# Batch 3's queries, keys and values all through the PV bank, in the third group of chunks

## The diff under test

Batch 3's queries move from bank 6 to bank 7. Its transposes go behind the second group's ninth chunk (S8) instead of the eighth (S7). Queries, keys and values stand behind S0, S3 and S6 of the third group; they stood behind S9 of the second, and S0 and S3 of the third. The wait for the queries' evacuation ahead of the third group moves to the keys, the two warming matmuls are left out, ScalarE evacuates the queries after the first exponential and the keys after the second group's maxima, and VectorE evacuates the values ahead of its ninth chunk instead of its sixth.

```diff
...
         even_ps = [PS[:, n, :].rearrange("p (k c) -> p k c", c=C) for n in (1, 2)]
 
         q_ps, k_ps, v_ps = (([PS[:, n, :]] * (B - 2) + [PS[:, m, :]] * 2) for n, m in ((2, 6), (1, 4), (2, 5)))
-        k_ps[B - 1], v_ps[B - 1] = PS[:, 7, :], PS[:, 7, :]
+        q_ps[B - 1], k_ps[B - 1], v_ps[B - 1] = PS[:, 7, :], PS[:, 7, :], PS[:, 7, :]
         tq_ps = [PS[:, 0, :]] * (B - 2) + [PS[:, 5, :], PS[:, 7, :]]
         ring_ps = PS[:, 0:4, :]
         e_ps = PS[:, 4:7, :]
...
                     max_rows(0, 0)
                 if s >= 1:
                     x_transposed(ln(1, s - 1), tq_ps[s - 1], xT_qkv[:, :], v_done, s - 1)
-                    qk(s - 1, (0, 1) if s < B else (0,))
+                    if s < B:
+                        qk(s - 1)
 
             def y_out(b, j):
 
...
                         elif at and not (step is y_out and at[1] % 2 == 0):
                             step(*at, *args)
             exps(0, 0, range(0, 1))
-            qk(B - 1, (1,))
+            qk(B - 1, (0,))
             exps(0, 0, range(1, 4))
             max_rows(0, 1)
+            qk(B - 1, (1,))
             exps(0, 0, range(4, 10))
             attention(0, [3])
             attention(1)
...
                 if b == B - 2:
                     pe.wait_ge(gelu_done, HB * B)
                 elif b == B - 1:
-                    pe.wait_ge(v_ok, b)
+                    pe.wait_ge(qk_evac, 4 * b + 2)
                 pe.matmul(k_ps[b], wqk_by_dim[:, C:2 * C], xT_qkv[:, :]).then_inc(qk_done, 1)
 
             def v(b):
...
             down(0, B - 1, (2,))
             attention(0, [1], {(1, "S1"): lambda: down(0, B - 1, (3,)), (1, "S2"): lambda: transposes(1, B - 2),
                                (1, "S3"): lambda: q(B - 2), (1, "S4"): lambda: k(B - 2), (1, "S5"): lambda: v(B - 2),
-                               (1, "S7"): lambda: transposes(1, B - 1), (1, "S9"): lambda: q(B - 1)})
-
-            pe.wait_ge(qk_evac, 4 * (B - 1) + 2)
+                               (1, "S8"): lambda: transposes(1, B - 1)})
+
             pe.wait_ge(v_ok, B - 1)
-            attention(0, [2], {(2, "S0"): lambda: k(B - 1), (2, "S3"): lambda: v(B - 1),
-                               (2, "S9"): lambda: warm(7, True)})
+            attention(0, [2], {(2, "S0"): lambda: q(B - 1), (2, "S3"): lambda: k(B - 1), (2, "S6"): lambda: v(B - 1)})
             pe.wait_ge(v_ok, B)
             attention(0, [3])
             attention(1)
...
                     v_rows(B - 2)
                 maxima(0, 1, c)
             for c in range(S_CHUNKS):
-                if c == 5:
+                if c == 8:
                     v_rows(B - 1)
                 maxima(0, 2, c)
             attention(0, [3])
```

## The computation

```python
x = x + 0.5 * ffn(layernorm(x), W1, b1, W2, b2, scale)     # 128 -> 512 -> 128, gelu
x = x + attn(layernorm(x), w_attn, b_attn, w_proj, b_proj)
x = x + 0.5 * ffn(layernorm(x), W1, b1, W2, b2, scale)
# attn:
q, k, v = split(x @ w_attn + b_attn)                        # 16 heads of 8
a = softmax(where(causal, q @ k.T / sqrt(8), -inf))
y = (a @ v) @ w_proj + b_proj
```

## The kernel as it stood

| what | value |
|---|---|
| median of 3 runs | 226.02 us |
| profiled execution, its own time | 225.41 us |
| profiled execution, span of the trace | 223.7 us |
| TensorE matmuls busy | 201.9 us (90%) |
| VectorE (DVE) busy | 187.8 us (84%) |
| ScalarE (ACT) busy | 146.3 us (65%) |
| GpSimd (POOL) busy | 110.6 us (49%) |
| chain that ended last | PE 56%, DVE 18%, issue 10%, ACT 5%, POOL 4%, DMA 3% |

### One profiled run, no edit

One profiled execution on the slowest core, in us unless ns is written; L12 is line 12 of the kernel. 1 busy time (PEld: TensorE's weight loads), 2 busy tenths in 40 slices (PEclk: granted clock), 3 DMA queues, 4 the chain that ended last, 5 costly groups with the idle time before them and its releaser, 6 DMA issues.

```text
span 223.7 us, 5944 instructions
## 1 busy us (share of the span) xinstructions
PE 201.9 (90%) x1755; PEld 104.8 (47%) x1755; DVE 187.8 (84%) x770; ACT 146.3 (65%) x264; POOL 110.6 (49%) x217
## 2 busy tenths in 40 slices
PE   4899999999966989999989899899899899999993
PEld 1568757546413233424333344333333345489763
DVE  4599969879978999999999989999989957838511
ACT  2262562540578788879879789789789896931440
POOL 3445301182395686686537547645657768303000
PEclk9999999999999799999999999999999999999999
DMA  5623039645044223362202202210200050023311
GB/s 179 185 79 98 17 111 299 187 139 206 0 146 146 70 75 126 110 197 73 63 14 75 74 7 73 71 56 23 67 1 2 3 176 17 1 98 80 108 50 47
DMA packets 20899, 19.86 MB, mean 89 GB/s; under 512 B 2062, under 2 KB 19852, under 8 KB 20876
## 3 DMA queue, kind: packets, MB, share of 16 engines
q1 hardware_dynamic: 20048, 19.04, 27.2%
q10 hardware_dynamic: 828, 0.53, 0.8%
HBM read 12.00 MB, written 7.37 MB: 87 GB/s over the span
## 4 chain that ended last, share of the span: by engine, by line
PE 56%; DVE 18%; issue 10%; ACT 5%; POOL 4%; DMA 3%; DVEq 1%; ACTq 1%; POOLq 0%
PE PS L927 11%; PE PS L905 11%; PE PS L1036 9%; DVE PS L1315 8%; PE PS L978 7%; DVE nmax L1315 6%; PE PS L1002 4%; PE PS L893 3%; DMA scale_bc<-in_L_ffn_scale 3%; PE PS L1063 2%; PE PS L941 2%; PE PS L1020 2%; PE PS L958 1%; ACT qf L739 1%; PE PS L1053 1%
## 5 line engine op out<-in xcount | busy, mean ns | idle before, releaser
L1315 DVE CUSTOM_DVE_ANT_0 PS<-PS,causal 128x512 f32<-128x512 f32 (+3 forms) x256 | 116.1, 528 | 6.7 <-PE PS L978 6.5
L749 ACT ACTIVATE PT<-PS 128x512 f32<-128x512 f32 x160 | 86.3, 593 | 8.8 <-PE PS L1002 7.3
L619 POOL TENSOR_SCALAR_AFFINE_SELECT PT<-PT 128x512 f32<-128x512 f32 x64 | 39.6, 641 | 32.6 <-ACT PT L749 32.3
L978 PE MATMUL PS<-kb,qb 48*128 48x512 bf16 (+3 forms) x256 | 52.1, 303 | 4.0 <-DVE nmax L1315 2.0
L1036 PE MATMUL PS<-PT,v_st 128*32 128x256 f32 (+2 forms) x640 | 50.7, 393 | 2.9 <-ACT yT_raw L787 2.2
L1002 PE MATMUL PS<-qb,kb 51*128 51x128 bf16 (+3 forms) x256 | 51.4, 303 | 0.3 <-ACT PT L749 0.2
L978 PEld LDWEIGHTS PS<-kb,qb 48*128 48x128 bf16 x256 | 17.7, 94 | 40.2 <-DVE nmax L1315 21.1
L1315 DVE DVE_READ_ACCUMULATOR2_ANT nmax<- 128x1 f32 x256 | 36.4, 142 | 0.0
L927 PEld LDWEIGHTS PS<-w2e,hT 128*128 128x128 f32 x256 | 30.2, 192 | 2.2 <-issue 2.1
L927 PE MATMUL PS<-w2e,hT 128*128 128x128 f32 x256 | 31.2, 276 | 0.0
L532 POOL TENSOR_TENSOR rstd<-var_eps,mhalf 128x4 f32<-128x4 f32 x12 | 12.3, 1026 | 35.0 <-DVE var_eps L1196 31.9
(11 more groups left out here) (106 smaller groups left out, 206.9 us busy)
## 6 DMA issues: line engine op xcount, KB each, us to landing
even_bc<-even_rows SPq DMA_DIRECT2D x7, 512.0 KB, 3.7
qb<-q_rows SPq DMA_DIRECT2D x32, 96.0 KB, 2.3
kb<-k_rows SPq DMA_DIRECT2D x32, 96.0 KB, 2.3
q_rows<-qp SPq DMA_DIRECT2D x4, 384.0 KB, 2.8
k_rows<-kp SPq DMA_DIRECT2D x4, 384.0 KB, 2.6
x_sb<-in_L_attn_x SPq DMA_DIRECT2D x4, 256.0 KB, 5.6
q_rows<-qp SPq DMA_DIRECT2D x4, 256.0 KB, 3.0
k_rows<-kp SPq DMA_DIRECT2D x4, 256.0 KB, 2.9
```

The source lines that it names most:

```text
L619: pool.affine_select(out=part, in_=part, compare_op=ALU.is_ge, fill=0.0, base=0, pattern=[[0, 4], [1, P]], channel_multiplier=-1).then_inc ...
L749: act.activation(PT[:, j % 2, c * 512:(c + 1) * 512], e_bank(j, c), ACT.Exp).then_inc(exp_done, 1)
L978: return pe.matmul(dst, rows_of(qb, hh, j, ROWS)[:, i * P:w], rows_of(kb, hh, j, ROWS)[:, 0:w])
L1315: return dve.tensor_tensor_reduce(out=src, in0=src, in1=causal[:, T - src.shape[1]:T], scale=-1.0, scalar=-NEG, op0=ALU.add, op1=ALU.min, ...
```

## Measured

New time over old: 0.9945, so faster.

| what | before | after |
|---|---|---|
| median of 20 runs | 226.73 us (225.18 to 228.81) | 225.73 us (224.27 to 226.46) |
| ratio, 95% interval | | 0.9945 (0.9919 to 0.9972) |
| profiled execution, its own time | 225.41 us | 225.99 us |
| profiled execution, span of the trace | 223.7 us | 224.2 us |
| ScalarE's copy of batch 2's transposed rows starts (last point ahead of the change) | 55.39 us | 57.07 us |

A forecast was written before the change was run, and what follows sets the result against it. VectorE's row maxima over score chunks, fed by TensorE, which waits on ScalarE, were taken to set the kernel's middle. Closing 1.33 us less a new 0.7 us gap takes about 0.6 us off 226.0: 225.4 us, range 224.0 to 226.7.

The forecast's parts named there:

- handed on to the end: Batch 0, second to fourth group: VectorE is busy throughout the 4 us afterwards, so time it loses there reaches the kernel's end.
- VectorE's first two gaps in the third group: VectorE's idle 0.82 and 0.51 us at the third group's start, 1.33 us together, should close.
- the gap of 1.04 us where the keys take their turn: Third group: VectorE's 1.04 us wait around the key turn stays, as keys now wait for queries to leave the same bank.
- The new gap ahead of the eighth chunk: Third group: values waiting for keys cost VectorE an estimated 0.7 us, less than their 1.16 us because finished chunks cover part.
- The reason given for the closed gaps: Third group: queries in the PV bank free the first chunk; table load and first exponential precede the queries' evacuation; 1.33 us closes.
- the low clock near the two warming matmuls: TensorE's mean granted clock is 0.57 in that stretch, but VectorE is busy throughout, so it should count little.
- the removal of the warming matmuls: Dropping the two warming matmuls should count little, since VectorE is busy throughout that stretch; no size given.
- The way to be slower: Three serial evacuations of one bank delay the values, fourth group starts about 1.4 us later, clock stays low: 227.5 us.

## Looking back

### Why the prediction was right in direction and range, and half the size

The main cause of the gain: between the second and the fourth group of batch 0 VectorE, which takes the row maxima, waits 0.85 + 0.57 = 1.42 us for the chunks of scores that TensorE makes; it waited 0.82 + 0.51 + 1.04 = 2.37 us. That is 0.95 us of the 1.18 us by which the traces differ from the last point ahead of the change, where ScalarE starts to copy batch 2's transposed rows, to the end. It waits less because ScalarE loads the exponential's table (1.28 us) and takes the first exponential ahead of the evacuation of batch 3's queries instead of behind it. In eight traces of seven kernels the time from batch 2's copy to the end, less VectorE's waits from there to the end of batch 1's first group, is nearly one number:

| kernel | to the end, us | VectorE's waits there, us | difference |
|---|---|---|---|
| before | 168.31 | 2.37 | 165.94 |
| before, second trace | 170.06 | 3.96 | 166.10 |
| before, queries in bank 7 alone | 168.09 | 2.49 | 165.60 |
| before, warming matmuls left out | 169.63 | 3.59 | 166.04 |
| changed | 167.13 | 1.42 | 165.71 |
| changed, warming matmuls put back | 167.18 | 1.43 | 165.75 |
| changed, queries' evacuation back ahead of the table load | 172.61 | 6.91 | 165.70 |
| the same, with the query matmul back ahead of the third group | 169.41 | 3.51 | 165.90 |

Times to the end differ by 5.5 us, the last column by 0.5 us. To within that 0.5 us, what a version changed showed at the end through VectorE's waits in this one stretch.

Point by point:

- That what VectorE loses between the second and fourth group "is handed on to the end" held, to within 0.5 us: the table shows it over all eight traces.
- That VectorE's first two gaps in the third group, 0.82 + 0.51 us, would close held; no wait is left before the first four chunks. That the gap of 1.04 us where the keys take their turn would stay was nearly so, 0.85 us. The new gap ahead of the eighth chunk, put at 0.7 us, was 0.57 us. Together these three give 2.37 - 1.42 = 0.95 us where 1.33 - 0.7, about 0.6 us, was forecast: two sizes, 0.2 and 0.1 us off, both on the same side.
- The reason given for the closed gaps, that the queries leave the exponentials' bank and the table load and the first exponential go ahead, is right only with its second half. With the queries in the PV bank alone the kernel took 225.51 us against 225.96 us (ratio 0.9991, 0.9952 to 1.0029): the wait only moved behind the first chunk, 2.49 us in all. With the queries' evacuation alone put back ahead of the table load, the changed kernel took 230.51 us, slower by 1.8% than the kernel before, but with the clock low for 10.2 us of its trace, so this isn't the order's price by itself. With the query matmul also put back ahead of the third group, the clock was at its full level through that group, and VectorE waited 1.72 + 0.57 = 2.29 us there, near the 2.37 us of before. That the free bank is needed for this order follows from the program, since the third transposed chunk uses the queries' old bank; it wasn't run.
- The step that failed is that the low clock near the two warming matmuls was put at next to nothing, because VectorE is busy throughout that stretch. It was read from one trace, in which the clock of 0.57 cost about 0.2 to 0.3 us: 168.31 us to the end, against 168.09 us with the queries in bank 7 and no low clock, where VectorE's waits were 0.12 us longer. In a second trace of the kernel before the low stretch lasted 6.8 instead of 3.4 us, TensorE lost its lead, VectorE waited another 0.71 + 0.55 + 0.33 us, and the end came 1.75 us later. The changed kernel's trace, and the one with the warming matmuls put back, have the clock at 1.00 there.
- What the low clock adds to the gain is known only as a remainder. In the executions whose granted clock reads 1.0 over the whole record, the kernel before took 225.04 to 225.27 us (5 of the 40 beside the experiments), and the changed one 224.27 to 224.53 us (8 of 20; a ninth reads 1.0 at 225.70 us): 0.7 to 0.8 us apart. At that clock the versions without the new order on ScalarE took about as long as the kernel before: 225.20, 225.28 and 225.41 us with the queries in bank 7 alone, and 225.12 us (at 0.999) with keys and values late but the query turn and the table load as before. So with the clock at its full level the change is worth 0.7 to 0.8 us, and what those versions lack of it is the new order. The ratio over all executions is worth 1.25 us. The other 0.5 us goes with the executions at a lower clock, and its cause stays open. The long low stretch of the kernel before can be a part of it. So can the low stretch at 9.9 to 13.3 us, ahead of the change, if it fell into more executions of one kernel than of the other; only traces show where the clock was low.
- That the removal of the warming matmuls "should count little" held for this change: put back, they moved the time from batch 2's copy to the end by 0.05 us. For the kernel before it is open. Without them it took 228.61 us against 225.96 us, 1.0% slower by the ratio; but in its trace 1.68 us had been lost before the edit, to a low clock at 9.2 to 12.6 us, and from batch 2's copy to the end it took 169.63 us, between the 168.31 and 170.06 us of the two traces with them. The clock was low for 6.8 us there, so leaving the matmuls out does not keep it up. Which of the other parts of the change does was not isolated. Later turns aren't enough: with keys and values late but the table load as before, the clock fell at 75.9 us as well.
- The time itself, forecast at 225.4 us and measured at 225.73 us, came out nearer than its parts, and that is luck. The forecast started from 226.02 us, the median of 3 executions, where 20 gave 226.73 us, 0.7 us more; and it took off 0.6 us where the medians differ by 1.00 us. The two errors run against each other.
- The way to be slower, that three evacuations of one bank in a row push the values back until the fourth group waits for them, did not happen in the changed kernel: VectorE took the values at 73.52 us and went through the remaining chunks without a wait.

The Trainium skill's page "TensorE: Matmul & The Clock Gate", in its Part 1 on the clock gate, says that the gate has just two levels, and that the number of matmuls that run at the lower one at a kernel's start varies from run to run. The traces agree on the levels: whole microseconds within the low stretches read 0.50 and outside them 1.00. In the middle of the kernel the low stretch varied too: two executions of the same kernel had 3.4 and 6.8 us of it.

### What to carry to other kernels

When two engines hand a bank back and forth, freeing the bank can just move the wait to the next instruction in line, as it did here, unless the work that the wait was really for (here a table load and one exponential) also moves ahead; look at what the next four instructions need before counting a wait as removed. A stretch of low TensorE clock in one trace is a sample, not a price: here the same kernel paid 0.2 to 0.3 us in one execution and about 1.8 us more in another. And two traces are compared from the last point ahead of the change, not from the start, when something random happens earlier.

### What the hardware showed that was not expected

- The low stretch in the middle does not hang on the two matmuls whose result nobody uses: the trace of the kernel before without them has it from 74.1 to 80.9 us, and a trace with them from 73.3 to 80.1 us, 6.8 us each. In the changed kernel neither trace, with or without them, has it.
- In both kernels' first 14 us the programs are the same, yet the trace after the change has TensorE at 0.5 of its clock from 9.9 to 13.3 us and the trace before does not; this came to 1.68 us. From 8 to 10 us TensorE was busy for 1.18 us in the trace after the change and for 1.28 us in the trace before.
- The switch to the exponential's table cost its 1.28 us and no more: in the kernel before with only the queries' bank changed, the evacuation ahead of the load ends at 64.79 us, the load runs from 64.81 to 66.09 us and the first exponential starts at 66.10 us. The Trainium skill's page "ScalarE: Activation LUTs", section "What ACT_TABLE_LOAD costs", gives about 1283 ns for the load and another 1380 ns of drain for every switch. The load agrees with the trace, the drain doesn't show in it.
